# First image's value projection out of the row of head maxima, two borrowed PSUM banks for the first round's maxima, later GpSimd scaling in the last round

**Profiler page.** The page is one execution under the profiler, slowest core; times in us unless marked ns, Lnnn a source line. Parts: engine busy times, 40 slices in busy tenths (PEclk is TensorE's granted clock), DMA queues, the critical chain, the costliest instruction groups (busy, mean ns, idle before and its releaser), DMA issues.

```text
span 1649.7 us, 25701 instructions
## 1 busy us (share of the span) xinstructions
PE 1603.9 (97%) x9399; PEld 1073.1 (65%) x9399; DVE 1159.5 (70%) x1961; ACT 1066.2 (65%) x1826; POOL 1120.7 (68%) x531
## 2 busy tenths in 40 slices
PE   7898999999999999999999999999999999999998
PEld 5433566666666666667666666666766666665667
DVE  6676677777777677776777777677777777766242
ACT  1455666767667666767666676766667666665754
POOL 2488766886766777676687766678676668868710
PEclk8799999999999999999999999999999999999999
DMA  6504031140412214141130414114041411400000
GB/s 183 147 20 122 20 104 44 44 124 20 128 39 90 59 33 116 39 129 28 70 90 23 126 39 125 29 52 110 20 129 39 113 36 46 109 20 7 7 7 20
DMA packets 47660, 111.69 MB, mean 68 GB/s; under 512 B 5808, under 2 KB 6448, under 8 KB 47536
## 3 DMA queue, kind: packets, MB, share of 16 engines
q1 hardware_dynamic: 47248, 109.86, 24.0%
q10 hardware_dynamic: 288, 0.20, 0.0%
HBM read 67.84 MB, written 41.94 MB: 67 GB/s over the span
## 4 chain that ended last, share of the span: by engine, by line
PE 88%; DVE 5%; ACT 3%; DMA 3%; issue 1%; SPq 0%; POOL 0%; ACTq 0%; POOLq 0%
PE bank L984 14%; PE acc L909 14%; PE scores L952 14%; PE scores L891 13%; PE scores L939 7%; PE bank L993 3%; PE scores L931 3%; PE bank L989 3%; PE acc L989 3%; PE scores L932 3%; PE scores L933 3%; DVE halfmax L770 3%; PE bank L1011 2%; PE bank L1015 2%; DMA k_stack<-parts_dram 1%; ACT turned L621 1%
## 5 line engine op out<-in xcount | busy, mean ns | idle before, releaser
L560 POOL TENSOR_TENSOR sum<-sum,probs 128x1024 f32<-128x1024 f32 x444 | 1040.1, 2372 | 382.7 <-PE acc L909 374.2
L770 DVE TENSOR_REDUCE halfmax<-bank 128x1 f32<-128x512 f32 x1007 | 667.2, 685 | 236.1 <-PE bank L984 230.3
L601 ACT ACTIVATE probs<-scores 128x512 f32<-128x512 f32 x896 | 515.4, 599 | 190.7 <-PE scores L891 187.5
L891 PE MATMUL scores<-q_stack,k_stack 97*128 97x512 f32 x1024 | 447.9, 454 | 3.0 <-DMA q_stack<-neg 2.9
L984 PE MATMUL bank<-k_stack,q_stack 96*128 96x512 f32 x992 | 424.1, 446 | 18.1 <-DVE halfmax L770 7.5
L984 PEld LDWEIGHTS bank<-k_stack,q_stack 96*128 96x128 f32 x992 | 187.8, 192 | 140.0 <-DVE halfmax L770 76.3
L952 PEld LDWEIGHTS scores<-v,turned 128*128 128x128 f32 x1952 | 251.1, 192 | 36.6 <-ACT turned L621 17.7
L952 PE MATMUL scores<-v,turned 128*128 128x128 f32 x1952 | 258.1, 276 | 4.3 <-ACT turned L621 3.8
L891 PEld LDWEIGHTS scores<-q_stack,k_stack 97*128 97x128 f32 x1024 | 194.8, 192 | 100.1 <-issue 78.8
L614 ACT ACTIVATE probs<-scores,negmax 128x1024 f32<-128x1024 f32 x128 | 142.7, 1114 | 153.2 <-DVE negmax L809 153.2
L909 PE MATMUL acc<-probs,v 128*32 128x512 f32 x1792 | 223.5, 611 | 0.0
(11 more groups left out here) (109 smaller groups left out, 1382.8 us busy)
## 6 DMA issues: line engine op xcount, KB each, us to landing
q_stack<-parts_dram SPq DMA_DIRECT2D x96, 256.0 KB, 5.2
k_stack<-parts_dram SPq DMA_DIRECT2D x96, 256.0 KB, 7.2
xin<-x_dram SPq DMA_DIRECT2D x16, 512.0 KB, 3.5
x<-x_dram SPq DMA_DIRECT2D x16, 512.0 KB, 3.5
parts_dram<-q_hi SPq DMA_DIRECT2D x16, 512.0 KB, 2.6
parts_dram<-q_lo SPq DMA_DIRECT2D x16, 512.0 KB, 3.1
parts_dram<-k_hi SPq DMA_DIRECT2D x16, 512.0 KB, 3.7
parts_dram<-k_lo SPq DMA_DIRECT2D x16, 512.0 KB, 4.1
```

What stands on the lines that cost most here:

```text
L560: pool.tensor_tensor(total, total, probs[:, ring_slot(i, half, kt), 2 * two:2 * two + 2, :], ALU.add).then_inc(added[two], 1)
L601: act.activation(dst, score_bank(i, index), ACT.Exp).then_inc(exp_done, 1)
L770: dve.tensor_reduce(halfmax[:, h, t, half:half + 1], banks[p][:, :], AX.X, ALU.max).then_inc(bank_free[p][VE], 1)
L891: pe.matmul(score_bank(i, index), ks[0:SPLIT + 1, i % 2, h, tile(kt)], qs[0:SPLIT + 1, q_half(i, half), h, :], start=True, stop=True).then ...
```

**Starting point.**

| | before |
|---|---|
| median of 3 runs (lowest to highest) | 1652.08 us (1648.71 to 1652.9) |
| profiled execution, its own time | 1651.49 us |
| its span in the profile | 1649.7 us |
| mean granted TensorE clock | 0.983 |
| busy: TensorE, VectorE, ScalarE, GpSimd | 97%, 70%, 65%, 68% |
| chain that ended last | PE 88%, DVE 5%, ACT 3%, DMA 3% |

**Computes.**

```python
# block 0: 4 heads of 32 channels; W, b per projection; N = 1024 pixels
xn = group_norm(x, 32 groups) * gn_scale + gn_bias
q, k, v = xn @ Wq + bq, xn @ Wk + bk, xn @ Wv + bv          # each (B, 4, 32, N)
h = softmax(q k^T / sqrt(128)) v                            # softmax over all 1024 keys
x = (x + h @ Wp + bp) / sqrt(2)
# block 1: one head of 128 channels
q, k, v = split(group_norm(x, 8 groups) @ qkv_w + qkv_b)
x = x + softmax(q k^T / sqrt(128)) v @ proj_w + proj_b
```

**Patch.** The second half of the first image's queries ("q0", 1, 0) and the next image's "var0" move from before the head's maxima to between the first of them. The first image's values leave the row of maxima: half 0 goes behind the head's shift, half 1 to gap 1 of the first round. "affine0" moves two gaps on. Values no longer use banks 3 and 4, while the maxima issued in the head or in the first round may. Block 1's first score tile waits for all uses of banks 3 and 4. In the round of the last image, GpSimd's scaling, forming and rstd pieces come behind later adds.

```diff
+LAST_ADD_THEN = {4: (("scale", 1, -1),), 5: (("form", 0, 0),), 8: (("rstd", 1, -1),), 20: (("scale", 0, 0),)}
 HEAD = [
     ("norm0", 0, 0, None, 0, None), ("stats0", 0, 1, None, None, 0),
     ("q0", 0, 0, 1, 1, 1), ("k0", 0, 0, 2, 2, 2), ("mean0", 0, 1, 3, None, 3), ("k0", 1, 0, 4, 4, 4),
-    ("q0", 1, 0, 5, 5, 5), ("var0", 0, 1, 6, None, 6),
+    ("q0", 1, 0, 13, 13, 13), ("var0", 0, 1, 15, None, 16),
 ] + [("max", n, 0, 10 + n, None, 10 + n) for n in range(FIRST)] + [
-    ("v0", 0, 0, 18, 18, None), ("v0", 1, 0, 19, 19, None), ("affine0", 0, 1, None, None, 20),
-    ("gather", 0, 0, None, None, 10 + FIRST), ("shift", 0, 0, 11 + FIRST, None, 11 + FIRST)]
-HEAD_GAPS = 12 + FIRST
+    ("affine0", 0, 1, None, None, 22), ("gather", 0, 0, None, None, 10 + FIRST),
+    ("shift", 0, 0, 11 + FIRST, None, 11 + FIRST), ("v0", 0, 0, 12 + FIRST, 12 + FIRST, None)]
+HEAD_GAPS = 13 + FIRST
 ROUND_FIRST = [...] + [
-    ("pv_a", 0, 0, 5, None, None), ("pv_b", 0, 0, 11, None, None)] + [
+    ("pv_a", 0, 0, 5, None, None), ("pv_b", 0, 0, 11, None, None), ("v0", 1, 0, 1, 1, None)] + [
...
 def in_head(piece):
-    return head_maximum(piece) or (piece[2] == 0 and piece[0] in ("q0", "k0", "v0"))
+    return head_maximum(piece) or (piece[2] == 0 and piece[0] in ("q0", "k0"))
...
-    for piece, _ in FIRST_PIECES + all_pieces(PE, images):
+    for piece, at in FIRST_PIECES + all_pieces(PE, images):
         if piece[0] in BANKED:
-            shared = (0, 1, 3, 4) if in_head(piece) else (0, 1)
+            shared = (0, 1, 3, 4) if in_head(piece) or (piece[0] == "max" and at < HEAD_GAPS + GAPS) else (0, 1)
...
-                    for piece, arg, offset in ADD_THEN.get(n, ()):
+                    for piece, arg, offset in (LAST_ADD_THEN if i == images - 1 else ADD_THEN).get(n, ()):
...
-                        for n in range(FIRST):
-                            pe.wait_ge(bank_free[bank_of(("max", n, 0))][VE], given_back(("max", n, 0)))
+                        for b in (3, 4):
+                            pe.wait_ge(bank_free[b][VE], max(given_back(p) for p in uses if bank_of(p) == b))
```

**Estimate beforehand.** VectorE was taken to bound the head and TensorE, 97% busy, the later rounds. The terms 4 - 1.8 + 4 = 6.2 us off 1652.1 gave about 1645.9; predicted 1646 us, 1640 to 1652 in 8 cases of 10.

**Outcome.** Run time went down by 0.6%.

| | before | whole change |
|---|---|---|
| median (lowest to highest) | 1652.08 us (1648.46 to 1652.9), 5 runs | 1641.17 us (1640.8 to 1641.97), 5 runs |
| ratio, 95% interval | | 0.994 (0.9926 to 0.9953) |
| span in the profile | 1649.7 us | 1639.0 us |
| mean granted TensorE clock of that run | 0.983 | 0.986 |

A forecast was written before the change was run, and what follows sets the result against it.

The forecast's parts named there:

- the forecast 6.2 us: Whole kernel: 4 us from the head, less 1.8 for a value half, plus 4 from banks, off 1652.1 us.
- the value projection's matmuls starved VectorE in the head: Head: VectorE idled 4.7 us beside the value projection; without these waits the first score comes about 4 us earlier.
- The half microsecond that the moved query half might cost: Head, among the first maxima: the moved second query half may make VectorE wait half a microsecond, an estimate.
- one value half would be free: Head: one value half falls into TensorE's 2.3 us wait for the shift and costs nothing.
- the other would cost 1.8 us in the first round: First round, where TensorE is short: the other value half gives 1.8 us back, from 2.08 us including latency.
- four banks would save 4 us of bank waits: First round: with four banks most of 7.6 us of TensorE's waits should go; 4 us were counted.
- The 7.6 us of waits: TensorE's waits, ascribed to the first round: 6.1 us for banks held by maxima, 1.5 us behind the low key half.
- The step from 7.6 to 4 us: First round: only 4 us counted, since GpSimd's adds and the probability ring come close behind as the next limit.
- GpSimd's later scaling would give nothing: Last image's round: two adds fill GpSimd's 6.29 us wait for reciprocals; scaling can't come earlier, so nothing counted.
- Its rival to a slower kernel: Head's row at half clock sooner, first round some 20 us longer: near 1656 us; slower by over 0.3%, chance 0.08.

**Why the prediction was nearly right, and which term was not.**

The main cause of the measured gain is the lending of two idle PSUM banks to the row maxima of the first round. Alone it took the kernel from 1652.88 to 1643.29 us (ratio 0.9947, 0.9924 to 0.997), where the whole change has 0.994 (0.9926 to 0.9953). In the first round the weight loads of the maxima then wait 6.6 us for VectorE to empty a bank, and before 19.8; lent only up to gap 24 of the round's 64 gaps (a gap is the slot behind one score), the banks left 1649.36 us beside 1650.81. Brought to one mean granted clock, by the slope of 1.23 us for 0.001 that 87 timed runs show, the lending gives 6.2 us and the whole change 6.6; the rest of the measured 10.9, some 4.3 us, goes with a higher mean clock, 0.9852 against 0.9813 and 0.9826 in 36 runs of before. Nothing in the forecast stood for that part, and whether the change causes it isn't shown. That the forecast 6.2 us lies so near the 6.6 is in part luck: the lending gave about 2 us more than it was counted for, and what later rounds hand back was not counted.

- The forecast said that the value projection's matmuls starved VectorE in the head, and that the first score would come 4 us earlier once they had left. It came 4.9 us earlier, and 5.2 with the values' move alone. The mechanism was right. The half microsecond that the moved query half might cost doesn't show: the first score came 4.4, 4.9 and 5.5 us earlier in three profiles with it moved.
- It said that one value half would be free in TensorE's wait for the shift, and that the other would cost 1.8 us in the first round. The lead fell from 4.9 to 3.1 us over the first four gaps: 1.8 us. But with the head's moves and only two banks it fell by 2.3, as a maximum then waits 1.11 us for ScalarE to empty the value's bank, and with the values' move alone by 3.1. The head's moves alone took 1650.07 us, ratio 0.9988 (0.9973 to 1.0004), which can't be told from nothing; at equal clock they gave at most about 1 us.
- It said that four banks would save 4 us of bank waits in the first round. This is the term that was mis-sized: the lending alone took 9.6 us off, about 6 at equal clock. Its base was read over too long a stretch. The 7.6 us of waits that it added up were waits of matmuls in 48 to 160 us; of the 6.1 us behind maxima 3.6 lay in the first round, of the 1.5 us behind the low key half 0.6, and the rest in the second, where nothing is lent. The lending ended all of the 3.6 us and still gained more than they were, as waits were also hidden under the matmul ahead: before their weight loads TensorE's maxima waited 19.8 us for VectorE in the first round, in 42 pieces, and 6.6 after. The step from 7.6 to 4 us, held back for GpSimd's adds and the probability ring, was a guess, and it made up by chance for a good part of the stretch read too long. TensorE shows no wait for the adds, and with the lending alone the first round took 70.4 us instead of 78.2.
- It left out what would be handed back. With the lending TensorE runs ahead, and then waits 1.9 and 0.9 us for the row maxima ahead of their transpose and 1.6 us for the stacked keys in the first round; and the second round is 1.5 us longer, 95.0 against 93.5, with 2.4 instead of 1.8 us of waiting for the keys. The lead over the kernel before grows from 3.1 us at gap 4 of the first round to 11.8 at gap 56, and 3.6 of it are handed back by the start of the third round.
- It said that GpSimd's later scaling would give nothing. With that part undone the kernel took 1641.72 us, and 1641.17 with it, which the runs don't tell apart.
- Its rival to a slower kernel, the head's row falling to half clock for longer, did not come. The row of 32-row matmuls is at 0.50 before and after, and in the profiles the first stretch at half clock lasts 27.3 us before and 23.9 after. In other profiles of kernels with the head's moves it lasted 23.9, 27.3 and 30.7 us, and in the last of these a lead of 5.5 us at the first score had shrunk to 1.7 by gap 8. It also lasted 30.7 us in two profiles without the head's moves, so nothing ties its length to them.
- 2.4 us of the two profiles' difference of 10.7 arise in the sixth round, where the change alters nothing. At about 543 us TensorE waits there for the stacked keys of that round, and in the profile before, the clock is at half from 543.6 us for 3.4 us. The round lasts 100.4 us there before, 98.1 after, and 97.0 in five of the other six profiles. TensorE's wait, before and then after:

```profile
543.01 0.70 PE L984 MATMUL bank<-k_stack,q_stack 96*128 96x512 f32 x2 [1.56 <-DMA k_stack<-parts_dram]
```

```profile
534.19 0.70 PE L986 MATMUL bank<-k_stack,q_stack 96*128 96x512 f32 x2 [0.84 <-DMA k_stack<-parts_dram]
```

One profile of each kernel can't say whether this is chance; the time of before itself scatters from 1648.46 to 1652.9 us in its first five runs.

How far the lending raises the clock stays open. Kernels with two banks in the later gaps had mean clocks of 0.9813 to 0.9833, and those with three or four 0.9837 to 0.9852. The profiles don't bear this out in the first round: with the head's moves alone and two banks, TensorE's weight loads waited 19.4 us for maxima and the round had 3.1 us at half clock; with the whole change it had 10.5. The Trainium skill describes in "TensorE: Matmul & The Clock Gate", section "A second HAM failure mode: psum-queue depth-cycling", another kernel that cycles through PSUM banks, in which short idle moments of TensorE come often enough that its clock swings between the two levels. The mean clocks of the runs would fit that, and these two profiles don't.

**What to carry to other kernels.**

Read TensorE's waits ahead of its weight loads as well as ahead of its matmuls, and over exactly the stretch in which the change acts: many waits of half a microsecond hide under the matmul ahead. Many small waits of this kind don't add up to the gain either: 13.2 us fewer of them brought about 6 us. Where a matmul and the reduce that empties its bank alternate, a third bank took the whole gain here: 1642.68 us against 1643.29 with four. And where an operation is moved out of a stretch that one engine bounds, follow the lead past the next few steps: 4.9 us at the first score were 3.1 four scores later. And before two profiles are compared up to some point, look at the clock of each: two kernels that do the same up to gap 24 of the first round stood 4.4 us apart there.

**What the runs showed of the hardware.**

TensorE's granted clock explains most of the scatter of this single-core kernel: before ranged from 1644.94 to 1659.7 us over 36 runs, with mean clocks from 0.988 down to 0.977, and a straight line in the clock takes up 85% of the variance of these runs. 0.001 of 1650 us is 3.3 us more at half clock, and costs 1.23 us, about 0.37 us for each; a matmul-bound stretch would cost 0.5, so part of the half clock seems to fall where TensorE has slack (an estimate from these figures).

The clock fell to its lower level (1.2 GHz) while TensorE was busy. Before, it fell at 24.8 us, and in the 4.80 us ahead of that TensorE was busy for 4.74; after, it fell at 23.7 us, with 4.48 of the 4.70 us ahead busy. It then stayed low in the head's row after, with TensorE 15.00 of 15.00 us busy at a granted clock of 0.50, in matmuls of 32 rows that run beside each other. It came back in the first round, among the scores, at 52.1 us before and 47.6 after; in one profile, that of the lending up to gap 24, it was also full for 3.4 us within the row. What in that row lets it fall wasn't tried.
